# Folding the maxima of expert weights with TensorE, and both spreadings of reciprocals in four banks

### Which function is being tuned?

```python
xn = _layernorm(x)
# attention, 16 heads of 16
Q, K, V = xn @ Wq.T + bq, xn @ Wk.T + bk, xn @ Wv.T + bv    # Q, K: elu(.) + 1
KV = einsum('bshd,bshe->bhde', K, V);  K_sum = K.sum(axis=1)
Z = 1.0 / (einsum('bshd,bhd->bsh', Q, K_sum) + 1e-06)
attn = einsum('bshd,bhde,bsh->bshe', Q, KV, Z) @ Wo.T + bo
# experts: each of 8 takes its 256 best tokens of a sequence
probs = softmax(xn @ gate_w);  g, m = top_k(probs.T, 256)
h = gelu(xin @ w1) @ w2                                     # xin: rows m of xn
out = x + attn + scatter_add(g * h, m)
```

### What was edited?

The fold of the maxima moves from one GpSimd instruction to a transposition and a small product on TensorE in blocks 10 and 11, with a maximum over the row and a spreading of it on VectorE between them; the scales follow in block 11. The two spreadings of reciprocals get four different banks, `pE`, `pD`, `pO` and `pQ`, and are both issued at step 4; VectorE's four products move to steps 5 and 6, in a new order. The turned probabilities of block 4 go to `pO` one step earlier. Waits are added where `pO` and `pQ` change hands.

```diff
+    FOLD_NB = PIECE_NB + SCAN0 + 1
...
-            ewall = sb("ewall", [P, 2, E], F32)
+            ewcol = sb("ewcol", [2 * E, 1], F32)
+            ewall = sb("ewall", [2 * E, P], F32)
...
-            banks_z = {True: ((pE, pD), (pE, pD)), False: ((pD, pKV), (pG, pQ))}
+            banks_z = {True: ((pE, pD), (pO, pQ)), False: ((pD, pKV), (pG, pQ))}
...
-                    if n == PIECE_NB + SCAN0:
-                        pool.wait_ge(sc_step, at(sc_step, 0, 0))
-                        g.partition_all_reduce(ewall[:, :, :].rearrange("p a e -> p (a e)"),
-                                               ewmax[:, :, :].rearrange("p a e -> p (a e)"), P,
-                                               bass.bass_isa.ReduceOp.max).then_inc(sc_fold, 1)
...
-                    v.tensor_copy(rows[lanes, :], pQ[lanes, :]).then_inc(rows_done, 1)
+                    v.tensor_copy(rows[lanes, :], pO[lanes, :]).then_inc(rows_done, 1)
...
+                def largest_of_rows():
+                    dve.wait_ge(sc_fold, at(sc_fold, 0, 0))
+                    v.tensor_reduce(ewcol[:, :], pO[0:2 * E, 0:P], AX.X, ALU.max).then_inc(sc_step, 1)
+                    dve.wait_ge(sc_step, at(sc_step, 0, 1))
+                    v.tensor_scalar(ewall[:, :], pO[0:2 * E, 0:P], ewcol[:, 0:1], None, ALU.max).then_inc(sc_step, 1)
+
                 def weight_scales():
-                    dve.wait_ge(sc_fold, at(sc_fold, 0))
-                    v.tensor_copy(ewpow[:, :, :], ewall[:, :, :]).then_inc(sc_step, 1)
-                    dve.wait_ge(sc_step, at(sc_step, 0, 1))
-                    v.tensor_scalar(ewpow[:, :, :], ewpow[:, :, :], 2.0 ** -60, None, ALU.max).then_inc(sc_step, 1)
+                    dve.wait_ge(sc_fold, at(sc_fold, 0, 1))
+                    v.tensor_scalar(ewpow[:, :, :].rearrange("p a e -> p (a e)"), pO[:, 0:2 * E], 2.0 ** -60, None, ALU.max).then_inc(sc_step, 1)
...
-                            if j in (4, 5):
-                                divide(m, j - 4, 0)
-                                divide(m, j - 4, 1)
+                            if j == 5:
+                                divide(m, 0, 0)
+                                divide(m, 1, 0)
+                                divide(m, 1, 1)
                             if j == 6:
+                                divide(m, 0, 1)
                                 add_x(m, 0)
...
-                        if n == PREP and j == 5:
+                        if n == PREP and j == 4:
                             turned_probs()
+                        if n == FOLD_NB and j == 4:
+                            largest_of_rows()
+                        if n == FOLD_NB + 1 and j == 4:
+                            weight_scales()
...
-                    if n == PIECE_NB + SCAN0 + 1:
-                        weight_scales()
...
+                    if u == 2 and n >= LAG:
+                        pe.wait_ge(qz_done, at(qz_done, n - LAG, 2))
...
-                    if not alone:
-                        pe.wait_ge(qz_done, at(qz_done, m, 2 * c - 1))
+                    if c == 1 and not alone:
+                        pe.wait_ge(qraw_done, at(qraw_done, m + LAG, 1))
+                        if m + LAG == PREP:
+                            pe.wait_ge(rows_done, at(rows_done, 0))
+                        if m + LAG == FOLD_NB:
+                            pe.wait_ge(sc_step, at(sc_step, 0, 2))
+                        if m + LAG == FOLD_NB + 1:
+                            pe.wait_ge(sc_step, at(sc_step, 0, 3))
...
-                        pe.wait_ge(qz_done, at(qz_done, m, DC * h + 1 if alone else DC + h))
+                        pe.wait_ge(qz_done, at(qz_done, m, DC * h + 1))
...
-                        if n == PREP and j == 4:
+                        if n == PREP and j == 3:
                             pe.wait_ge(prob_done, at(prob_done, PREP - 1, 1))
-                            pe.wait_ge(qraw_done, at(qraw_done, n, 1))
-                            turn_probs(pe, 0, pQ)
+                            turn_probs(pe, 0, pO)
+                        if n == FOLD_NB and j == 3:
+                            pe.wait_ge(sc_step, at(sc_step, 0, 0))
+                            t.transpose(pO[0:2 * E, 0:P], ewmax[:, :, :].rearrange("p a e -> p (a e)"), ident[:, :]).then_inc(sc_fold, 1)
+                        if n == FOLD_NB + 1 and j == 3:
+                            pe.wait_ge(sc_step, at(sc_step, 0, 2))
+                            t.matmul(pO[:, 0:2 * E], ewall[:, :], ident[0:2 * E, 0:2 * E], start=True, stop=True).then_inc(sc_fold, 1)
                         if s2:
-                            if j == 3:
-                                reciprocals(m, 0)
...
-                        if n == PREP and j == 6:
-                            pe.wait_ge(rows_done, at(rows_done, 0))
...
                             if j == 4:
+                                reciprocals(m, 0)
                                 reciprocals(m, 1)
```

More of the change, by code:

```diff
@@ L1083, in fold_scales @@
                                     AX.X, ALU.max).then_inc(sc_step, 1)
-                def weight_scales():
-                    dve.wait_ge(sc_fold, at(sc_fold, 0))
-                    v.tensor_copy(ewpow[:, :, :], ewall[:, :, :]).then_inc(sc_step, 1)
-                    dve.wait_ge(sc_step, at(sc_step, 0, 1))
-                    v.tensor_scalar(ewpow[:, :, :], ewpow[:, :, :], 2.0 ** -60, None, ALU.max).then_inc(sc_step, 1)
-                    dve.wait_ge(sc_step, at(sc_step, 0, 2))
+                def largest_of_rows():
[3 more added lines that the diff above has]
+                    v.tensor_scalar(ewall[:, :], pO[0:2 * E, 0:P], ewcol[:, 0:1], None, ALU.max).then_inc(sc_step, 1)
+                def weight_scales():
+                    dve.wait_ge(sc_fold, at(sc_fold, 0, 1))
+                    v.tensor_scalar(ewpow[:, :, :].rearrange("p a e -> p (a e)"), pO[:, 0:2 * E], 2.0 ** -60, None, ALU.max).then_inc(sc_step, 1)
+                    dve.wait_ge(sc_step, at(sc_step, 0, 3))
                     bits = ewpow[:, :, :].bitcast(U32)
                     v.tensor_scalar(bits, bits, EXP_MASK, None, ALU.bitwise_and).then_inc(sc_step, 1)
-                    dve.wait_ge(sc_step, at(sc_step, 0, 3))
+                    dve.wait_ge(sc_step, at(sc_step, 0, 4))
                     v.reciprocal(ewrec[:, :, :].rearrange("p a e -> p (a e)"), ewpow[:, :, :].rearrange("p a e -> p (a e)")).then_inc(sc_step, 1)
-                    dve.wait_ge(sc_step, at(sc_step, 0, 4))
+                    dve.wait_ge(sc_step, at(sc_step, 0, 5))
                     v.tensor_scalar(scales[:, :, 0], ewpow[:, 0, :], 2.0 ** -14 / XSCALE, None, ALU.mult)
@@ L1165, in body @@
                             if j == 2:
-                                dve.wait_ge(sc_step, at(sc_step, 0, 5))
+                                dve.wait_ge(sc_step, at(sc_step, 0, 6))
                                 fetch_scales(dve, 0, 0)
```

### What did one profiled run look like?

One profiled execution on the slowest core, in us unless ns is written; L12 is line 12 of the kernel. 1 busy time (PEld: TensorE's weight loads), 2 busy tenths in 40 slices (PEclk: granted clock), 3 DMA queues, 4 the chain that ended last, 5 costly groups with the idle time before them and its releaser, 6 DMA issues. The chain is left out here.

```text
span 1927.1 us, 39422 instructions
## 1 busy us (share of the span) xinstructions
PE 1886.5 (98%) x13815; PEld 1278.1 (66%) x13815; DVE 1309.7 (68%) x2612; ACT 1239.9 (64%) x1980; POOL 1033.0 (54%) x947
## 2 busy tenths in 40 slices
PE   7999999999999999999999999999999999999998
PEld 4566666666676666666666666666666666666666
DVE  6788898787866777755688876555555555555556
ACT  6876676676746666666666666666666666666664
POOL 5656555566644555545555554555554555555452
PEclk9999999999999999999999999999999999999999
DMA  6888697678956555566767766675766667676757
GB/s 182 221 229 225 195 237 214 198 230 229 251 164 143 121 121 139 120 165 161 183 150 166 166 166 159 149 187 147 178 163 156 164 145 186 153 186 155 181 118 216
DMA packets 448902, 338.24 MB, mean 176 GB/s; under 512 B 224758, under 2 KB 430331, under 8 KB 448763
## 3 DMA queue, kind: packets, MB, share of 16 engines
q1 hardware_dynamic: 383674, 253.84, 47.1%
q0 software_dynamic: 48864, 66.88, 19.2%
q10 hardware_dynamic: 16224, 15.73, 2.5%
HBM read 185.61 MB, written 100.40 MB: 148 GB/s over the span
## 5 line engine op out<-in xcount | busy, mean ns | idle before, releaser
L1916 PE MATMUL pY<-w2s,hid 128*128 128x256 f16 x6144 | 756.6, 273 | 0.8 <-DVE hid L1760 0.8
L1901 PE MATMUL pH<-xgT,w1s 128*128 128x512 f16 (+1 forms) x3120 | 747.7, 376 | 1.4 <-DMA xgT<-xg 1.4
L1916 PEld LDWEIGHTS pY<-w2s,hid 128*128 128x128 f16 x6144 | 599.7, 98 | 180.7 <-DVE yo L1776 3.6
L1760 DVE SCALAR_TENSOR_TENSOR hid<-gel,cur,hid 128x512 f16<-128x512 f32 (+1 forms) x520 | 384.3, 739 | 446.9 <-ACT hid L1704 345.9
L1682 POOL DMA_INDIRECT acc<-yo,idx x254 | 407.1, 1603 | 516.9 <-DVE yo L1776 443.8
L1701 ACT ACTIVATE gel<-pH,cur 128x512 f32<-128x512 f32 (+1 forms) x520 | 353.8, 680 | 477.8 <-PE pH L1901 403.4
L1901 PEld LDWEIGHTS pH<-xgT,w1s 128*128 128x128 f16 x3120 | 305.1, 98 | 252.6 <-DMA xgT<-xg 1.8
L1704 ACT ACTIVATE hid<-gel,cur 128x512 f16<-128x512 f32 (+1 forms) x520 | 372.0, 715 | 17.1
L217 POOL DMA_INDIRECT xg<-table,idx x256 | 291.2, 1138 | 112.1 <-issue 58.2
L1247 PE MATMUL pP<-wkv,xT 128*128 128x512 f16 x768 | 206.2, 387 | 7.1 <-DVE bias_rows L968 4.2
L719 POOL TENSOR_SCALAR xm<-xring,moments 128x256 f32<-128x256 f32 x128 | 124.4, 982 | 74.0 <-DVE xhl L989 66.5
(11 more groups left out here) (226 smaller groups left out, 1934.5 us busy)
## 6 DMA issues: line engine op xcount, KB each, us to landing
stage<-in_w SPq DMA_DIRECT2D x160, 512.0 KB, 5.1
xring<-in_x SPq DMA_DIRECT2D x16, 1024.0 KB, 6.4
x2ring<-in_x SPq DMA_DIRECT2D x16, 1024.0 KB, 7.1
table<-xhl SPq DMA_DIRECT2D x32, 512.0 KB, 4.4
mix<-x2ring SPq DMA_DIRECT2D x32, 512.0 KB
acc<-zeros SPq DMA_DIRECT2D x16, 1024.0 KB, 4.6
fmix<-mix SPq DMA_DIRECT2D x48, 256.0 KB
facc<-acc SPq DMA_DIRECT2D x48, 256.0 KB
```

The costliest lines, as they stand in the source:

```text
L1760: v.scalar_tensor_tensor(out=hid[:, hc % 4, 1, w], in0=gel[:, hc % 2, w], scalar=cur[expert_of(b, q)][:, 1:2], in1=hid[:, hc % 4, 0, w], o ...
L1901: last = t.matmul(pH[hc % 4][:, tok], w[:, aw, c, hc * P:(hc + 1) * P], xgT[i][:, ad, c, tok], start=k == 0 and c == 0, stop=k == 2 and c ...
L1916: last = t.matmul(pY[s // 2][:, s % 2, :], hid[:, hc % 4, ad, s * P:(s + 1) * P], w[:, aw, hc, :], start=hc == 0 and k == 0 and s % 2 == 0 ...
```

### How fast was the old version?

| | before |
|---|---|
| median of 3 runs | 1927.13 us (1922.39 to 1928.64) |
| the profiled execution | 1928.94 us, span 1927.1 us |
| TensorE (PE) busy | 1886.5 us, 98% of the span |
| VectorE (DVE) busy | 1309.7 us, 68% |
| ScalarE (ACT) busy | 1239.9 us, 64% |
| GpSimd (POOL) busy | 1033.0 us, 54% |
| TensorE's granted clock, mean | 0.994 |

### Faster or slower?

The edit hardly moved the run time (-0.43%).

The changed kernel takes 1916.05 us (median of 8 runs, 1915.07 to 1918.02), the kernel before 1924.24 us (8 runs, 1921.12 to 1928.64): a ratio of 0.9957, with a 95% interval of 0.9946 to 0.9968. By the ratio that is 8.3 us less (6.2 to 10.4).

A forecast was written before the change was run, and what follows sets the result against it. TensorE, only just, sets the time, with 11.8 us of waits on the path. Gains of 2.8 and 3.7 us less losses of 0.3 and 0.6 us left 5.6 us, so 1921.5 us; predicted 1921 us, from 1914.5 to 1927.

The forecast's parts named there:

- VectorE would take back half of each wait in the blocks with weight scanning (5 to 8): Four blocks with weight scanning: about 0.95 us of each 1.66 us wait returns before the output; 0.7 us gained each, 2.8 us.
- the fold would leave the path: Block after GpSimd's fold: 1.8 us product wait plus 2.4 us gained, less about 0.5 us: 3.7 us; new products cost 0.6 us.
- 4.2 us of waits: Block after GpSimd's fold: 1.8 us of product wait plus 2.4 us behind GpSimd's standstill, expected to go.
- 0.5 + 0.6 us: Fold's costs: about 0.5 us for VectorE's fold part and scales ahead of its products, 0.6 us for two small products and waits.
- the block with the copied probabilities would lose 0.3 us: Block copying the turned probabilities: it waits for that copy ahead of the second spreading, about 0.3 us lost.
- that leaves 5.6 us: Whole kernel: gains of 2.8 and 3.7 us less losses of 0.3 and 0.6 us leave 5.6 us, so 1921.5 us.
- the 9.4 us of waits before the spreadings: TensorE between 70 and 530 us: 9.4 us of waits for VectorE's products before the spreadings of reciprocals, all on the path.
- more slack on VectorE could bring the gain near 11.8 us: If VectorE has more slack than the block examined shows, the gain nears 11.8 us and the time 1915.5 us.
- the new waits for VectorE could cost some 3 us each: Two fold blocks and copying block: waits cost some 3 us each, output waits take back all 1.66 us: 1931 us.

### Why was the prediction right in kind and low in size?

It forecast 1921 us, 5.6 us less by its sum, and faster; by the ratio of the runs, 8.3 us less were measured, 1916.05 us beside 1924.24. (The sum counted from 1927.13 us, the median of the first three runs; from 1924.24 us it would have given 1918.6.) The main cause of the outcome is that waits of TensorE, which sets the time here, were shortened in two independent ways. Taking the fold from GpSimd alone gained 5.0 us (3.3 to 6.7): GpSimd had stood still some 13 us around an instruction of 0.52 us, and the block behind it (block 10; a block is TensorE's work on one sequence) took 38.95 us, 33.06 with the fold moved. Separate banks for the two spreadings of reciprocals together with the new order of VectorE's products gained 4.0 us alone (2.1 to 6.2).

- **That VectorE would take back half of each wait in the blocks with weight scanning (5 to 8): right.** The forecast was 0.7 us gained a block out of a wait of 1.66, since TensorE would then wait 0.95 us for VectorE's products at a later place, before the first output. Block 7 took 34.56 us before and 33.81 us after, a gain of 0.75. With four banks, the spreadings at their old steps and the products in their old order it took 34.54 us, with the new order 33.80: it is the order on VectorE that gains. That the new order needs the separate banks is argued and was not run. The wait before the first output measured 1.16 us, and 0.86 us with the two spreadings apart.
- **That the fold would leave the path: right in kind, too small.** The forecast for the two fold blocks, 10 and 11, was 3.7 us less 0.6 us for new products and waits, so 3.1 us. In the traces they became 4.6 us shorter together (38.95 + 32.70 us to 33.57 + 33.44). Before, block 10 stood 6.25 us above a block without waits (32.70 us), of which the forecast had counted 4.2 us of waits; after, the two blocks stand 1.6 us above it, where the forecast had counted 0.5 + 0.6 us. The lower clock behind block 10's wait of 1.81 us makes up at most 0.9 us: with that wait filled and the clock at 1.00 the block still took 38.07 us, and with the banks and the order alone, the clock at 1.00 too, 38.91 us. The new fold's own wait for VectorE was 0.88 us.
- **That the block with the copied probabilities would lose 0.3 us: right.** Block 4 took 0.41 us more, with a wait of 0.47 us.
- **The step that fell short is the sum "that leaves 5.6 us": it took TensorE's gain to be waits alone, and only in the blocks that it named.** Besides the fold blocks, it left out three terms. First, the two spreadings in one piece save 0.30 us in a block with no wait at all (32.70 to 32.40 us; with them pulled apart again, 32.70). Of that, blocks 3, 9, 12 and 13 kept 1.2 us. Second, block 2, whose 0.89 us of wait were counted in the 9.4 us of waits before the spreadings but not in the sum; it went from 33.66 to 32.40 us. Third, the clock: in the trace before, behind three of the five waits of 1.66 us or more TensorE's granted clock fell for some microseconds, down to 0.57 on the mean of four, and blocks 5 and 8 took 1.6 and 1.5 us longer than blocks 6 and 7. Filling those waits with useless products, with nothing else changed, made the kernel before 2.1 us faster (0.4 to 3.8). How much of the 8.3 us is clock stays open: over all runs, the time not granted, (1 - mean granted clock) x span, was 6.7 and 7.2 us before and 4.8 us after, but also 7.2 us with the banks and the order alone, which gained 4.0 us.
- **That more slack on VectorE could bring the gain near 11.8 us: it did not.** Output waits of 5.6 us remained. That 1916.05 us lie near the 1915.5 us forecast for this case is luck: the sum had counted from a time 2.9 us too high.
- **That the new waits for VectorE could cost some 3 us each, the strongest case against the change: they did not, but they can.** They were 0.47 us in the block with the copy and 0.88 us in the first fold block. With the products left at their old steps and both spreadings at step 4 they were 3.06, 3.03 and 2.55 us, and the kernel took 1938.28 us.

Between the first and the last denominators the trace after is 11.85 us shorter than the one before (472.28 to 460.43 us). With blocks 5 and 8 of before put at 34.55 us, as if the clock had not fallen in them, 8.8 us are left: 2.9 us in blocks 5 to 8, 4.6 us in the fold blocks, 1.3 us in block 2, 1.2 us in blocks 3, 9, 12 and 13, less 0.4 us in block 4 and 0.8 us in blocks 14 and 15, where the changed kernel shows a wait of 0.43 us for a DMA and one of 0.60 us before the first output. That is near the measured 8.3.

How GpSimd's standstill reached TensorE, in the timelines of GpSimd, ScalarE and TensorE before:

```profile
336.38 0.52 POOL L765 PARTITION_ALL_REDUCE ewall<-ewmax  x1 [5.66 <-issue]
344.19 3.68 POOL L719 TENSOR_SCALAR xm<-xring,moments 128x256 f32<-128x256 f32 x4 [7.30 <-issue]
345.15 0.51 ACT L801 ACTIVATE xhl<-xm,rstd 128x256 f16<-128x256 f32 x1 [5.21 <-POOL xm L719]
...
346.75 0.38 PE L1247 MATMUL pP<-wkv,xT 128*128 128x512 f16 x1 [1.17 <-ACT kv L809]
```

The first centring behind the fold starts after 7.30 us of idle time, ScalarE waits 5.21 us for it, and TensorE 1.17 us for ScalarE. Why GpSimd stood still: the same trace shows two pairs of instructions on GpSimd's queue, one on the line of the fold and one on the line of the centring.

```profile
L765 POOLq MODIFY_POOL_CONFIG  x2: 4/4/4, 330.7 to 330.7; - x2
L719 POOLq MODIFY_POOL_CONFIG  x2: 88/88/88, 336.9 to 336.9; - x2
```

Each pair stands where one of the idle stretches begins. The Trainium skill, "GPSIMD Engine Reference", section "Instruction dispatch", says that the first call to freshly loaded GpSimd code pays about 6 us that no instruction of the profile shows. The trace agrees for the fold, with 5.66 us idle before it. That the 7.30 us after it are the same cost, paid for going back to ordinary work, is inferred from the second pair and was not tried.

### What carries over to other kernels?

When a wait for a shared buffer is taken away, ask what the engine on the other side does in that time: here VectorE's list, not the bank, set the pace of the dense blocks, and separate banks without a new order gained nothing that shows. A rare instruction can hold its engine far longer than its own row says; look at the idle time on both sides of it, and move it if another engine can do it in small pieces. A sum of waits leaves out what the waits bring with them and what a change saves in blocks without a wait: measure whole blocks from one landmark to the next, and look at the granted clock behind each long wait.

### What did the runs show of the hardware that was not expected?

A separate visit to the spreadings costs TensorE 0.30 us beyond their products, to within 0.01 us wherever nothing waits. These products use 64 rows of the array at a time, those around them 128. The Trainium skill, "TensorEngine Tiling (Array Packing)", section "Key Properties", says that a change of tiling mode drains TensorE; that fits one change fewer each way, but no run here separates it from other causes.

The clock's fall is not settled by the length of the wait. Behind waits of 1.66 us it fell once and stayed at 1.00 twice in the trace of the kernel before; behind one of 1.95 us in the kernel with the fold alone it stayed at 1.00. Behind three waits of 2.55 to 3.06 us in the kernel with the old order it fell each time, behind one of 3.02 us in the kernel with the banks and the order alone it did not, and in no window behind the output waits of up to 1.23 us in the changed kernel. What decides it was not tried.
